# AdaLN block with gated scan and MoE: modulation read from PSUM, rounded halves first, weight chunks rounded on GpSimd

## What was changed

- The first modulation block (shift and scale, 512 columns) is loaded in two halves: x's first half, the scale half, x's second half, the shift half. For batch 0, VectorE reads scale and shift straight from PSUM; the 1 of (1 + scale) is put there by a product of constants. Batch 1's go through ScalarE as before.
- One warm-up product fewer. The logarithm table is loaded right after the first Silu.
- For h1 and h2, ScalarE makes the rounded part straight from PSUM first and the full value afterwards (before: the full value, then the rounded part from it).
- The q, k and ig products are split into a step with the hi parts and a step with the lo part.
- All six feed-forward chunks are rounded by GpSimd instead of ScalarE.
- In the last expert tile of a batch the hi products of both halves come first. The sum of channel half 1 is scaled by VectorE instead of ScalarE.
- The four plans are reordered. Some semaphores are merged.

Core of the diff (plans: the heads of the lists):

```diff
 TENSOR_PLAN = """
-    warm.3 shift.0 shift.1 gate.0 chan t1.0.0 t1.0.1 gate.1 q.0 k.0 v.0 ig.0 ga.0 ssk.0 ssv.0 og.0 t1.1.2 u.0 q.1 mem.0
+    ones warm.2 scale shift.0 gate.0 shift.1 chan t1.0.0 t1.0.1 gate.1 q.0 qlo.0 k.0 klo.0 v.0 ig.0 iglo.0 ssk.0 ssv.0
+    ga.0 t1.1.2 u.0 og.0 mem.0 q.1 qlo.1 oc.0 k.1 klo.1 vo.0 v.1 wo.0 ig.1 tw.0 iglo.1 ga.1 ssk.1 t2.0 og.1 ssv.1
...
 SCALAR_PLAN = """
-    shift.0 rstd.0.0.0 rstd.0.0.1 shift.1 gate.0 rstd.0.1.0 rstd.0.1.1 wsm.0 wsm.1 h1.0 wsm.2 q.0 wsm.3 wsm.4 wsm.5
-    gate.1 xconv.0 sqk.0 chunk.0 sqv.0 ig.0 ga.0 rk.0 rv.0 og.0 h1.1 chunk.1 sqm.0 q.1 rm.0 k.1 sqo.0 wsm.6 ro.0
-    chunk.2 gated.0 v.1 xconv.1 wo.0 ig.1 chunk.3 ga.1 rk.1 h2.0 rv.1 silu.0.0 chunk.4 chunk.5 hid.0.0 silu.0.1 og.1
+    rstd.0.0.0 gate.0 rstd.0.0.1 rstd.0.1.0 shift.1 rstd.0.1.1 wsm.0 wsm.1 wsm.2 h1hi.0.0 h1hi.0.1 h1.0.0 h1.0.1 gate.1
+    wsm.3 wsm.4 q.0 xconv.0 sqk.0 sqv.0 ig.0 rk.0 rv.0 ga.0 wsm.5 h1hi.1.0 h1hi.1.1 h1.1.0 h1.1.1 sqm.0 og.0 rm.0 q.1
...
 POOL_PLAN = """
-    wsm.0 wsm.1 rstd.1.0 vcentre wsm.2 wsm.3 wsm.4 sqq.0 chunk.0 wsm.5 rstd.1.1 wsm.6 sqq.1 chunk.1 sqv.1 sqk.1 chunk.2
-    chunk.3 rstd.0.2 chunk.4 chunk.5 rstd.1.2 elow.0 rstd.0.3 elow.1 elow.2 elow.3 elow.4 elow.5 rstd.1.3 elow.6 elow.7
+    wsm.0 wsm.1 wsm.2 vcentre wsm.3 chunkhi.0 wsm.4 chunk.0 chunkhi.1 rstd.1.0 rstd.1.1 chunkhi.2 wsm.5 chunk.1 chunk.2
+    sqq.0 chunkhi.3 chunkhi.4 chunk.3 wsm.6 chunk.4 sqv.1 chunkhi.5 chunk.5 sqq.1 sqk.1 rstd.0.2 rstd.1.2 elow.0
...
+            def load_wmod_half(o, ready):
+                sp.dma_start(wmod_raw[0][:, :, o:o + C], wmod[:, :, o:o + C]).then_inc(ready, 16)
+
             sp.dma_start(cT_sb[:, :], cT).then_inc(s("cT_in"), 16)
-            load_wmod(0)
             load_x(0, x_in[0], 0)
+            load_wmod_half(C, wmod_in[3])
             load_x(0, x_in[1], 1)
...
+            load_wmod_half(0, wmod_in[0])
...
+            def h1hi(b, c):
+                act.wait_ge(s("par_in"), 32)
                 act.wait_ge(s("t1_psum"), 3 if b else 2)
-                full_then_high(b, a_hi[b], H1, lambda c: col("ln1w", c), lambda c: col("ln1b", c), "h1_full", "h1_hi")
+                nc.scalar.activation(a_hi[b][:, c, :], H1[:, c, :], ACT.Identity, scale=col("ln1w", c),
+                                     bias=col("ln1b", c)).then_inc(s("h1_hi"), 1)
+
+            def h1(b, c):
+                act.wait_ge(s("h1_hi"), KC * b + c + 1)
+                nc.scalar.activation(H1[:, c, :], H1[:, c, :], ACT.Identity, scale=col("ln1w", c),
+                                     bias=col("ln1b", c)).then_inc(s("h1_full"), 1)
...
             def scaled0(b, p):
 
-                dve.wait_ge(s("mod_shift_sb"), b + 1)
+                if b:
+                    dve.wait_ge(s("mod_shift_sb"), 1)
+                else:
+                    dve.wait_ge(s("mod_scale"), 1)
                 dve.wait_ge(s("var0"), parts(b, p))
                 for t in tiles(p):
                     at["scaled", b, p] = done(nc.vector.scalar_tensor_tensor(
-                        tok(W[b][1])[:, t, :], tok(W[b][0])[:, t, :], mv[b][:, t, 0:1], mod[:, b, 1, :],
+                        tok(W[b][1])[:, t, :], tok(W[b][0])[:, t, :], mv[b][:, t, 0:1], mod[:, b, 1, :] if b else PA(0)[:, 0, 0:C],
                         ALU.subtract, ALU.mult))
...
+            def sum_out(b):
+                dve.wait_ge(s("gbc_ready"), 1)
+                dve.wait_ge(s("msum_psum"), KC * b + 2)
+                nc.vector.tensor_scalar(W[b][0][:, 1, :], PS[2 * b][:, 1, :], gbc[:, 1, b:b + 1], None,
+                                        ALU.mult).then_inc(s("msum_dve"), 1)
+
...
+            def small_high(name, b, out, hi, hi_ready):
+                pe.wait_ge(s("wsm_ready"), MATS.index(name) + 1)
+                for k in range(KC):
+                    pe.wait_ge(s(hi_ready), KC * b + k + 1)
+                    for m in range(KC):
+                        mm(out[:, m, :], mat(wsm_hi, name, k, m), hi[:, k, :], start=k == 0, stop=False)
+                        mm(out[:, m, :], mat(wsm_lo, name, k, m), hi[:, k, :], start=False, stop=False)
...
+            def scale():
+
+                pe.wait_ge(s("cB_ready"), 1)
+                pe.wait_ge(wmod_in[3], 16)
+                for k in range(KC):
+                    last = mm(PA(0)[:, 0, 0:C], cB4[:, k, 0, :], wmod_raw[0][:, k, C:2 * C], start=False,
+                              stop=k == KC - 1)
+                last.then_inc(s("mod_scale"), 1)
```

More of the change, by code:

```diff
@@ L86 @@
+    t3.0 up.1.5 down.1.3 up.1.6 logits.0 down.1.4 down.1.5 up.1.7 wt.0 down.1.6 down.1.7 eup.0.0 tm.1 eup.0.1 eup.0.2
+    edown.0.0 edown.0.1 eup.0.3 edown.0.2 eup.0.4 t3.1 eup.0.5 edown.0.3 eup.0.6 logits.1 edown.0.4 eup.0.7 edown.0.5
+    edown.0.6 wt.1
 """
 SCALAR_PLAN = """
-    shift.0 rstd.0.0.0 rstd.0.0.1 shift.1 gate.0 rstd.0.1.0 rstd.0.1.1 wsm.0 wsm.1 h1.0 wsm.2 q.0 wsm.3 wsm.4 wsm.5
-    gate.1 xconv.0 sqk.0 chunk.0 sqv.0 ig.0 ga.0 rk.0 rv.0 og.0 h1.1 chunk.1 sqm.0 q.1 rm.0 k.1 sqo.0 wsm.6 ro.0
@@ new lines @@
+    silu.0.5 silu.0.6 hid.0.5 hid.0.6 h2hi.1.0 h2hi.1.1 silu.0.7 h2.1.0 h2.1.1 silu.1.0 hid.0.7 hid.1.0 acc.0 silu.1.1
+    silu.1.2 hid.1.1 ehigh.0.0 silu.1.3 hid.1.2 silu.1.4 hid.1.3 h3.0 silu.1.5 silu.1.6 hid.1.4 hid.1.5 exp.0 hid.1.6
+    ehigh.0.1 silu.1.7 ehigh.0.2 hid.1.7 acc.1 ehigh.0.3 esilu.0.0 ehid.0.0 esilu.0.1 ehid.0.1 esilu.0.2 ehid.0.2
+    ehigh.0.4 esilu.0.3 ehid.0.3 ehigh.0.5 esilu.0.4 ehigh.0.6 h3.1 esilu.0.5 esilu.0.6 ehid.0.4 ehigh.0.7 ehid.0.5
+    exp.1 ehid.0.6 esilu.0.7 ehigh.0.8 ehid.0.7 ehigh.0.9
@@ L98 @@
 """
 VECTOR_PLAN = """
[L101 to L110, removed]
+    var0.0.0 var0.0.1 scaled0.0.1 scaled0.0.0 shifted.0.0 var1.0.0 shifted.0.1 var1.0.1 scaled hn1.0.0 hn1.0.1 vsum
@@ new lines @@
+    modc var0.1.2 h1lo.0.0 h1lo.0.1 conv.0.0 conv.0.1 xlo.0.0 xlo.0.1 scaled0.1.2 shifted.1.2 var1.1.2 a1.0 uk.0
+    hn1.1.2 uv.0 gamma.0 mem.0 conv.1.0 h1lo.1.0 h1lo.1.1 osig.0 o1.0 conv.1.1 sqe.0 gbc gated.0 outlo.0 xlo.1.0
+    xlo.1.1 wo.0 var2.0 hn2.0 a1.1 gamma.1 modg.1 modg.0 h2lo.0 uk.1 uv.1 prod.0.0 mem.1 hidlo.0.0 prod.0.1 prod.0.2
+    hidlo.0.1 o1.1 sqe.1 osig.1 prod.0.3 gated.1 outlo.1 hidlo.0.2 hidlo.0.3 wo.1 prod.0.4 var2.1 hidlo.0.4 prod.0.5
+    hn2.1 hidlo.0.5 prod.0.6 h2lo.1 hidlo.0.6 prod.0.7 hidlo.0.7 prod.1.0 prod.1.1 hidlo.1.0 sum3.0 gated3.0 hidlo.1.1
@@ L111 @@
+    prod.1.2 plus_x.0 var3.0 hidlo.1.2 prod.1.3 hn3.0 hidlo.1.3 prod.1.4 prod.1.5 h3lo.0 hidlo.1.4 lgsub.0 prod.1.6
+    hidlo.1.5 topk.0 hidlo.1.6 prod.1.7 wt.0 hidlo.1.7 egated.0.0 sum3.1 egated.0.1 gated3.1 elo.0.0 egated.0.2 elo.0.1
+    plus_x.1 var3.1 elo.0.2 egated.0.3 hn3.1 elo.0.3 egated.0.4 egated.0.5 elo.0.4 egated.0.6 lgsub.1 h3lo.1 elo.0.5
+    elo.0.6 topk.1 egated.0.7 wt.1 elo.0.7
 """
 POOL_PLAN = """
-    wsm.0 wsm.1 rstd.1.0 vcentre wsm.2 wsm.3 wsm.4 sqq.0 chunk.0 wsm.5 rstd.1.1 wsm.6 sqq.1 chunk.1 sqv.1 sqk.1 chunk.2
@@ L234, in adaln_block_kernel @@
         x_in = [sem(f"x_in{i}") for i in range(NB + 1)]
-        wmod_in = [sem(f"wmod_in{i}") for i in range(3)]
-        for name in "rstd0_ rstd1_ sqk_ready sqv_ready".split():
+        wmod_in = [sem(f"wmod_in{i}") for i in range(4)]
+        for name in "sqk_ready sqv_ready".split():
             for b in range(NB):
@@ L307, in _ @@
             load_wsm(3)
-            sp.dma_start(wg_sb[:, :, :], wgate).then_inc(s("wg_in"), 16)
+            sp.dma_start(wg_sb[:, :, :], wgate).then_inc(wsm_in[3], 16)
             for n, (kind, i) in enumerate(CH):
@@ L369, in _ @@
                 nc.gpsimd.memset(const[:, i:i + 1], v)
-            nc.gpsimd.memset(gtmp[:, :, :], 0.0)
+            nc.gpsimd.memset(gtmp[:, 0, :], 1.0 / P)
+            nc.gpsimd.memset(gtmp[:, 1, :], 1.0)
             for b in range(NB):
@@ L471, in _ @@
             act.wait_ge(s("const_ready"), 1)
+            table(LOG_SET)
             def to_high_and_full(b, hi, full, ps, scale, bias, ready):
@@ L478, in to_high_and_full @@
                                          bias=bias(c)).then_inc(s(ready), 1)
[L480 to L486, removed]
             def wsm_high(m):
@@ L628, in wo, with h2hi, h2 @@
                     nc.scalar.activation(W[b][3][:, c, :], PB(b)[:, c, :], ACT.Copy).then_inc(s("wo_sb"), 1)
-            def h2(b):
+            def h2hi(b, c):
                 act.wait_ge(s("t2_psum"), b + 1)
-                full_then_high(b, b_hi[b], PB(b), lambda c: col("ln2w", c), lambda c: col("ln2b", c), "h2_full", "h2_hi")
+                nc.scalar.activation(b_hi[b][:, c, :], PB(b)[:, c, :], ACT.Identity, scale=col("ln2w", c),
+                                     bias=col("ln2b", c)).then_inc(s("h2_hi"), 1)
+            def h2(b, c):
+                act.wait_ge(s("h2_hi"), KC * b + c + 1)
+                nc.scalar.activation(PB(b)[:, c, :], PB(b)[:, c, :], ACT.Identity, scale=col("ln2w", c),
+                                     bias=col("ln2b", c)).then_inc(s("h2_full"), 1)
             def silu(b, f):
@@ L700, in _ @@
             steps = {
```

(73 more changed lines are left out.)

57 lines of the change are left out of this document (25 added, 32 removed).

## The computation

```
mod = silu(c) @ Wmod                      -> sa, ca, ga, sb, cb, gb   (each 256 wide, per batch)
h  = LN(x) * (1 + ca) + sa
x  = x + ga' * attn(h)                    # ga' = sign(ga) * max(|ga|, 0.25)
h  = LN(x) * (1 + cb) + sb
x  = x + gb' * moe(h)                     # 16 experts, top 4, plus a shared one

attn(h): h1 = LN(h)*w+b; q, k, v = h1 @ Wq, Wk, Wv; x_conv = silu(causal conv of h1)
         gates = sigmoid(x_conv @ ...); scan over time; norms per head; out @ Wo
         h2 = LN(h + out)*w+b; attn = h + out + (silu(h2 @ Wgate) * (h2 @ Wval)) @ Wout
```

## Baseline

| | before |
|---|---|
| median of 3 runs | 392.58 us (391.22 to 394.12) |
| profiled execution's own time | 390.89 us |
| its span in the profile | 389.1 us |
| PE busy | 372.3 us (96%) |
| DVE / ACT / POOL busy | 247.3 / 207.4 / 104.7 us |
| mean granted TensorE clock | 0.989 |
| chain that ended last | PE 85%, ACT 7%, DVE 5%, POOL 1% |

### Its profile

How to read it: one execution, slowest core, us unless ns; L and a number is a source line. 1 busy time by engine, 2 the same in 40 slices (tenths; PEclk the granted TensorE clock), 3 DMA queues, 4 the chain that set the end, 5 groups by cost and what they waited for, 6 DMA issues and landing times.

```text
span 389.1 us, 4561 instructions
## 1 busy us (share of the span) xinstructions
PE 372.3 (96%) x1586; PEld 286.2 (74%) x1586; DVE 247.3 (64%) x437; ACT 207.4 (53%) x324; POOL 104.7 (27%) x87
## 2 busy tenths in 40 slices
PE   8897988799999999999998999999999999999995
PEld 3674645567778788888886888888888888888883
DVE  3898968667678582839785555555555555545663
ACT  3689989785873627544563334433333433345442
POOL 1375019504001111213351111221111231134310
PEclk9899999989999999999999999999999999999999
DMA  7901001400020100152334432323443334224321
GB/s 239 351 0 56 1 0 56 146 16 0 2 97 39 42 0 3 40 163 72 135 105 128 162 123 96 94 97 105 143 126 100 94 96 103 73 67 140 131 83 54
DMA packets 18695, 34.81 MB, mean 89 GB/s; under 512 B 2512, under 2 KB 5968, under 8 KB 18672
## 3 DMA queue, kind: packets, MB, share of 16 engines
q1 hardware_dynamic: 18672, 34.52, 28.2%
HBM read 33.39 MB, written 1.11 MB: 89 GB/s over the span
## 4 chain that ended last, share of the span: by engine, by line
PE 85%; ACT 7%; DVE 5%; POOL 1%; issue 1%; DVEq 0%; ACTq 0%; POOLq 0%
PE ps L1327 12%; PE ps L1328 12%; PE ps L1329 12%; PE ps L1361 5%; PE ps L1365 5%; PE ps L1362 5%; PE ps L1092 4%; PE ps L1109 4%; PE ps L1093 4%; PE ps L1278 4%; PE ps L1283 4%; PE ps L1279 4%; PE ps L1126 2%; ACT L457 2%; PE ps L1142 1%; ACT w L466 1%
## 5 line engine op out<-in xcount | busy, mean ns | idle before, releaser
L366 POOL TENSOR_TENSOR wsm_lo<-w,wsm_hi 128x768 fp32r<-128x768 f32 (+1 forms) x40 | 70.6, 1766 | 208.3 <-ACT wsm_hi L682 175.8
L1327 PE MATMUL ps<-b_hi,wsm_hi 128*128 128x512 f32 x200 | 79.2, 396 | 1.7 <-DVE w L1044 1.7
L1329 PE MATMUL ps<-b_lo,wsm_hi 128*128 128x512 f32 x200 | 78.9, 395 | 0.0
L1328 PE MATMUL ps<-b_hi,wsm_lo 128*128 128x512 f32 x200 | 78.9, 395 | 0.0
L694 ACT ACTIVATE a_hi<-w 128x512 fp32r<-128x512 f32 x50 | 31.6, 632 | 85.5 <-DVE w L1044 83.2
L1040 DVE TENSOR_TENSOR w<-w,gate_b 128x512 f32<-128x512 f32 x44 | 43.5, 989 | 40.1 <-ACT w L688 40.1
L1049 DVE TENSOR_TENSOR a_lo<-w,a_hi 128x512 fp32r<-128x512 f32 x50 | 34.6, 692 | 31.2 <-ACT a_hi L694 31.0
L688 ACT ACTIVATE w<-ps 128x512 f32<-128x512 f32 x50 | 29.9, 597 | 34.6 <-PE ps L1329 34.5
L1327 PEld LDWEIGHTS ps<-b_hi,wsm_hi 128*128 128x128 f32 x200 | 37.7, 188 | 10.9 <-DVE w L1044 2.2
L1044 DVE TENSOR_TENSOR w<-w,ps 128x512 f32<-128x512 f32 x50 | 34.4, 688 | 16.0 <-PE ps L1329 12.3
L1329 PEld LDWEIGHTS ps<-b_lo,wsm_hi 128*128 128x128 f32 x200 | 37.7, 188 | 8.8
(11 more groups left out here) (166 smaller groups left out, 587.1 us busy)
## 6 DMA issues: line engine op xcount, KB each, us to landing
w<-in_wmoe SPq DMA_DIRECT2D x33, 384.0 KB, 3.2
gate_b<-w_rows SPq DMA_DIRECT2D x16, 256.0 KB, 3.9
stage<-in_wff SPq DMA_DIRECT2D x4, 512.0 KB, 6.6
gate_b<-w_rows SPq DMA_DIRECT2D x8, 224.0 KB, 3.4
w<-in_wmod SPq DMA_DIRECT2D x3, 512.0 KB, 5.1
w<-in_wsm SPq DMA_DIRECT2D x3, 512.0 KB, 8.3
w<-in_x SPq DMA_DIRECT2D x3, 512.0 KB, 5.4
gate_b<-w_rows SPq DMA_DIRECT2D x8, 192.0 KB, 3.5
```

The costliest lines, as they stand in the source:

```text
L366: return nc.gpsimd.tensor_tensor(lo, raw, f32(hi), ALU.subtract)
L1327: mm(bank, mgu(wsm_hi, slot, k, which), b_hi[b][:, k, :], start=k == 0, stop=False)
L1328: mm(bank, mgu(wsm_lo, slot, k, which), b_hi[b][:, k, :], start=False, stop=False)
L1329: last = mm(bank, mgu(wsm_hi, slot, k, which), b_lo[b][:, k, :], start=False, stop=k == KC - 1)
```

## Forecast, written ahead of the run

TensorE was taken to bound the kernel, busy 372.3 of 389.1 us. Gains summing to 4.7 us, less perhaps 0.5 for new waits, gave about 4.2 us: 388.4 us, range 384.5 to 392.8.

## On the chip

Faster: a run takes 1.6% less time than it did.

The changed kernel took 385.75 us (385.01 to 388.12, six runs) against 392.11 us before (391.12 to 394.12, six runs): a ratio of 0.984, 95% interval 0.981 to 0.988, so 6.4 us faster. Its profiled execution took 385.01 us, against 390.89 us; the spans are 383.2 and 389.1 us, 5.9 us apart.

The account below looks back on a forecast made before the run.

Parts of the forecast that it names:

- The head, 1.7 us: Head: modulation read from PSUM starts about 1.0 us earlier, and rounded part first takes 0.75 us off q's path.
- The chunks ahead of the second norm, 1.5 us: Attention part: chunk rounding and remainder stand before batch 0's second norm; freeing ScalarE and splitting chunks earlier gains 1.5 us.
- ScalarE's stretch near 35 us, 0.7 us: ScalarE-bound stretch around 35 to 43 us: six roundings fewer on ScalarE gain 0.7 us.
- The clock, 0.5 us from the head: 16 to 24 us: less idle time gives back some of the clock of 0.83, say 0.5 us.
- The tail, 0.3 us: Tail: the 0.70 us scaling runs on two engines, but its first half was already hidden, so 0.3 us gained.
- New waits, 0.5 us: No place named: new waits from the reordered plans take perhaps 0.5 us back.
- The other side, 397 us: og's weights and batch 1's norm wait behind GpSimd's chunks; TensorE stalls some 6 us more; slower by over 1%: 0.11.

Follow-up runs that it names:

- the execution that took 394.96 us: The changed kernel with the six feed-forward chunks rounded by ScalarE again and GpSimd's list in the old order for them; measured 394.61 us over ten runs.

## Afterwards

### Why the prediction was right

It forecast 388.4 us, 4.2 us faster, and the kernel became 6.4 us faster, inside the range. The direction and the frame held (only TensorE's idle time and its clock can be won), but several terms were credited to the wrong steps. That their sum came out inside the range is in part luck: the largest term, 1.7 us in the head, measured 0.5 us at first and 0.1 us a little later, while 2.1 us of clock behind batch 0's second norm and 1.8 us in the expert part came in unforeseen.

In the two traces the gain is 2.9 us by which the h2 transposes of batch 0 come earlier, 2.1 us of clock right behind them and 1.8 us in the expert part, less 0.9 us in the feed-forward part. The main cause is that ScalarE no longer rounds the chunks, in lists that keep GpSimd's chunk work away from the VectorE steps that TensorE waits for. Neither half brought anything without the other, in the orders that were run: with the rounding given back to ScalarE, the changed kernel took 394.6 us (392.7 us with GpSimd's roots put first) instead of 385.75; with the rounding moved to GpSimd and nothing else changed, the kernel before took 401.4 us instead of 392.5, and 397.3 us with all of it early in GpSimd's list. The second cause, about 1.8 us, is a collision of GpSimd with VectorE in the top-4 step of batch 1, which held up the remainder of h3 behind it: with two steps moved for that alone, the kernel before took 389.6 us. The changed kernel has such a collision there too (VectorE's last small operation of that step takes 1.39 us at 197.29 us, instead of 0.23), but VectorE now makes the remainder of h3 ahead of it, and TensorE waits for neither.

Where the rounding costs time in the new order shows in the execution that took 394.96 us, 10.0 us over the changed kernel's in span. TensorE was 2.5 us behind at the gated output's first statistic (VectorE had waited 3.6 us for a root behind GpSimd's chunk, and ScalarE had rounded two chunks by then) and 3.5 us at its product, whose rounded part came later from ScalarE. A slow stretch of the clock made it 4.5 us, GpSimd's chunk in front of the second norm's root 6.6 us, and another slow stretch 8.1 us. With the roots put first the subtraction stretched the norm by 2.0 us instead. Part of the gain is the clock. It varies from run to run in both kernels, and the measured 6.4 us hold some of that: at mean clocks of 0.994 to 0.995 the kernel before took 389.2 to 389.7 us, the changed one at 0.996 386.0 and 386.5 us.

Not run: the modulation read from PSUM, the rounded half first, the split products and the tail, each taken back alone.

- *The head, 1.7 us* (modulation started sooner, and the rounded part made first). The step that failed. VectorE's modulation did start earlier, at 7.51 us instead of 8.80 (forecast: 1.0 us earlier; ScalarE's two copies, put at 0.85 us, overlap and end 0.75 us after 8.03). But batch 0's first product came only 0.5 us earlier, and by the last of q, k and v 0.1 us was left. The lead was spent in ScalarE's list, whose timeline in the kernel after shows it, beside VectorE's:

```profile
11.83 0.87 DVE L805 SCALAR_TENSOR_TENSOR hm<-w,rr,ps 128x256 f32<-128x256 f32 x2 [0.59 <-ACT rr L473]
...
16.42 0.63 ACT L493 ACTIVATE wsm_hi<-w 128x512 fp32r<-128x512 f32 x1 [1.03 <-DMA w<-in_wsm]
...
16.95 1.43 ACT L510 ACTIVATE a_hi<-ps,par_sb 128x512 fp32r<-128x512 f32 x2
```

  The second root stands behind the gate's copy, which waits for its load, and the first rounded part stands behind a weight whose load lands at 16.42 us. The rounded part began at 16.95 us. Before, the full value had begun at 16.85 us, and the rounded part behind it at 17.63. What was left is these 0.7 us, and TensorE's half clock now lay on q.
- *The chunks ahead of the second norm, 1.5 us.* The place was right: the h2 transposes came 2.9 us earlier. The mechanism was wrong: before the change the statistics were ready 0.3 us before GpSimd was. They now come 2.3 us earlier, by the order upstream: 1.17 us because ig of batch 1 no longer waits for the convolution, and 1.16 us because ig is split and the transposes that feed the norm go ahead of its second part. The first is shown: with one half of the convolution put back behind the gated output, the statistics came 1.2 us later and the changed kernel took 387.9 us, 2.2 us more. The second is read from the two traces. The chunks do matter upstream: with their rounding back on ScalarE the statistics came 4.6 us later.
- *ScalarE's stretch near 35 us, 0.7 us.* The wait there went from 1.8 to 1.3 us, but at 55.7 us TensorE stood where it had stood before, within 0.2 us. Two new waits, 0.4 us at 30.6 us and 0.6 us at 42.3 us, took it back. The convolution done early took nothing: from the first product of v to the gated output's first statistic the changed kernel needed 31.4 us with it and 31.4 us with it put back.
- *The clock, 0.5 us from the head.* The head's slow clock stayed (0.79 against 0.83). The second one, behind the norm, did go, for 2.1 us. The head's slow clock had nothing to give: an execution of the changed kernel with a longer wait at the second norm had the full clock in the head, and TensorE reached the gated output's first statistic at 55.67 us all the same. With TensorE's wait at the second norm made 2.6 us long in the changed kernel, longer than the 2.1 us before the change, the clock held and the time was 387.6 us; with a chunk moved there it was 3.4 us long, and the clock held again. So that wait alone was not what had lowered it. With ScalarE rounding again, a wait of 2.6 us had 0.54 (80 to 82 us) and 0.60 (82 to 84 us) behind it. What decides it is open.
- *The tail, 0.3 us.* Nothing: from the last tile's first down product to the end 7.2 us in both (381.87 to 389.1, 376.00 to 383.2). With the products of both halves interleaved, TensorE waits 0.6 us for ScalarE's half, which starts 1.5 us behind that product instead of 1.3.
- *New waits, 0.5 us.* 0.8 us, in front of batch 1's scan input. Mis-sized a little.
- *The expert part.* Not forecast, and worth 1.8 us. The 1.7 us wait near 204 us stood in the list of waits of the kernel before, and the forecast has no term for it.
- *The other side, 397 us.* It named GpSimd's copies in front of its own roots, at 1.5 to 2.5 us each. They took 1.04 us. What makes them dangerous is that VectorE stands still beside them: with the chunks moved alone, four operations that take 1.38 us together took 7.00 us.

### What to carry to other kernels

Before work goes to an idle GpSimd, look at what VectorE does at that moment: place it where VectorE waits anyway, or beside steps that kept their duration (here statistics and MAX8), and not right behind the GpSimd result that VectorE is waiting for. An operation that takes many times its usual duration and ends with another engine's is a sign of a collision, and its wait is not fixed. A chain of waits names the last arrival; look up when the second came before you price its removal.

### What the runs showed of the hardware

VectorE's operations were stretched beside GpSimd's: four scalings of 128x256 from 1.38 to 3.40, 4.18, 5.62 and 7.00 us, a copy of 128x16 from 0.18 to 1.50 us, beside subtractions, squares and casts of GpSimd. Statistics and MAX8 kept their durations. The Trainium skill, page "SBUF — State Buffer", section "Who interferes with whom", says that VectorE and GpSimd share a pair of ports as an exclusive lock, that a VectorE operation with two SBUF inputs, or a copy or tensor_scalar in a two-port mode, contends for it, and that the other one "fully blocks"; by these durations the traces agree. In the run with 7.00 us the four scalings took 1.11, 2.50, 1.12 and 2.50 us, each beside one cast or subtraction of GpSimd that started within 0.12 us of it, and each ended 0.15 us behind that one. So each waited for one operation of GpSimd, and the waits added up because GpSimd had no pause. By the records two of the four began 0.01 us ahead of GpSimd's operation and waited all the same.

The granted clock of one and the same kernel differed from run to run, and its time with it: the kernel before took 389.2 us at 0.995 and 395.2 us at 0.981. Half of full speed is 1.2 GHz, full speed 2.4. In one run of the kernel before with the chunks moved, TensorE idled 8.85 us and then had 0.50 from 85 to 90 us; in the changed kernel idle times of 2.6 and 3.4 us left it at 1.00.
